# Value products one moment later, row counts summed ahead of the shares, and block means made behind the first weights

**Trace summary.** The page is one execution under the profiler, slowest core; times in us unless marked ns, Lnnn a source line. Parts: engine busy times, 40 slices in busy tenths (PEclk is TensorE's granted clock), DMA queues, the critical chain, the costliest instruction groups (busy, mean ns, idle before and its releaser), DMA issues.

```text
span 1008.5 us, 20247 instructions
## 1 busy us (share of the span) xinstructions
PE 861.0 (85%) x7356; PEld 649.9 (64%) x7356; DVE 656.5 (65%) x1203; ACT 586.5 (58%) x853; POOL 355.0 (35%) x629
## 2 busy tenths in 40 slices
PE   4678999889899867888851599999999999999990
PEld 2233333433333436777741499999999999999990
DVE  3776655778544645777747677667676766757633
ACT  1357787466778425777631367565665756666543
POOL 2555433454422222333210504443434344343321
PEclk9899999999999988999985599999999999999995
DMA  9321231222200100000006466757666575776416
GB/s 279 64 43 37 38 44 32 44 38 51 45 17 17 32 16 2 2 22 22 22 2 234 164 213 187 238 167 234 199 209 223 177 233 178 233 204 194 146 22 177
DMA packets 87735, 113.41 MB, mean 112 GB/s; under 512 B 57963, under 2 KB 77112, under 8 KB 78840
## 3 DMA queue, kind: packets, MB, share of 16 engines
q1 hardware_dynamic: 78840, 100.52, 32.6%
q0 software_dynamic: 8832, 12.06, 6.5%
HBM read 87.53 MB, written 12.45 MB: 99 GB/s over the span
## 4 chain that ended last, share of the span: by engine, by line
PE 70%; DVE 11%; ACT 9%; issue 5%; DMA 4%; POOL 1%; SPq 1%; DVEq 0%; ACTq 0%; POOLq 0%
PE PS L1642 13%; PE PS L1644 13%; PE PS L1643 13%; PE PS L1466 6%; PE PS L1376 5%; PE PS L1443 4%; ACT PF L661 3%; PE PS L1437 2%; ACT CPT L683 2%; PE PS L1515 2%; PE PS L1538 2%; DVE CLG L1066 2%; PE PS L1550 2%; PE PS L1396 2%; PE PS L1339 2%
## 5 line engine op out<-in xcount | busy, mean ns | idle before, releaser
L661 ACT ACTIVATE PF<-PS 128x1024 f32<-128x1024 f32 x190 | 185.5, 1024 | 62.3 <-PE PS L1443 62.0
L1642 PE MATMUL PS<-XH,WH 128*128 128x256 f32 x736 | 212.5, 289 | 1.7 <-DVE XL L1264 1.4
L1644 PE MATMUL PS<-XH,WL 128*128 128x256 f32 x736 | 210.3, 286 | 0.0
L1643 PE MATMUL PS<-XL,WH 128*128 128x256 f32 x736 | 210.3, 286 | 0.0
L1260 DVE TENSOR_TENSOR WL<-RAWW,WH 128x2048 fp32r<-128x2048 f32 x69 | 157.8, 2288 | 28.3 <-ACT WH L767 28.3
L1642 PEld LDWEIGHTS PS<-XH,WH 128*128 128x128 f32 x736 | 143.1, 194 | 2.3 <-DVE XL L1264 1.8
L1643 PEld LDWEIGHTS PS<-XL,WH 128*128 128x128 f32 x736 | 143.3, 195 | 0.0
L1644 PEld LDWEIGHTS PS<-XH,WL 128*128 128x128 f32 x736 | 143.1, 194 | 0.0
L767 ACT CAST WH<-RAWW 128x2048 fp32r<-128x2048 f32 x69 | 131.4, 1904 | 16.4 <-DMA RAWW<-in_experts 16.4
L613 POOL DMA_INDIRECT YA<-EO,NOW x46 | 90.8, 1975 | 131.0 <-DMA YA<-EO,NOW 70.8
L778 ACT ACTIVATE SG<-PS 128x512 f32<-128x512 f32 x92 | 55.2, 599 | 117.6 <-PE PS L1644 116.7
(11 more groups left out here) (205 smaller groups left out, 1478.3 us busy)
## 6 DMA issues: line engine op xcount, KB each, us to landing
RAWW<-in_experts SPq DMA_DIRECT2D x69, 1024.0 KB, 5.0
XD<-X SPq DMA_DIRECT2D x4, 512.0 KB, 2.9
YA<-X SPq DMA_DIRECT2D x4, 512.0 KB, 5.3
X<-YA SPq DMA_DIRECT2D x8, 256.0 KB, 4.5
out<-X SPq DMA_DIRECT2D x8, 256.0 KB, 2.1
X<-in_x SPq DMA_DIRECT2D x1, 1024.0 KB, 7.8
hide<-in_hides SPq DMA_DIRECT2D x1, 800.0 KB, 6.4
X<-in_x SPq DMA_DIRECT2D x1, 768.0 KB, 8.2
```

Of the source, the lines that this page charges most:

```text
L661: act.activation(PF[:, n % GSLOTS], ps_s[:, n % GBANKS].rearrange("p e n -> p (e n)"), ACT.Exp, scale=SCALE).then_inc(s_gexp, 1)
L1642: pe.matmul(into, hs, hm, start=start, stop=False, skip_group_check=True)
L1643: pe.matmul(into, hs, lm, start=False, stop=False, skip_group_check=True)
L1644: return pe.matmul(into, ls, hm, start=False, stop=stop, skip_group_check=True)
```

**Starting point.**

- time, median of 3 runs: 1011.19 us (1010.97 to 1013.88)
- the profiled execution: 1010.34 us, span 1008.5 us
- PE busy: 861.0 us (85% of the span)
- DVE busy: 656.5 us (65%)
- ACT busy: 586.5 us (58%)
- POOL busy: 355.0 us (35%)
- PE busy in 50 to 350 us (self-attention): 273.5 us
- PE busy in 532 to 565 us (routing): 5.95 us, granted clock 0.50
- DVE busy in 532 to 565 us: 28.0 us
- PE busy in 565 to 980 us (blocks): 410.5 us

**Computes.**

```python
# self-attention, global and then local
probs = jax.nn.softmax(scores, axis=-1)
return jnp.einsum('bhqk,bhkd->bhqd', probs, v)
...
# experts
topk_p, topk_i = jax.lax.top_k(probs, TOP_K)
topk_p = topk_p / topk_p.sum(axis=-1, keepdims=True)
for e, gw, uw, dw in experts:
    sel = topk_i == e
    mask = sel.any(axis=-1)
    w_tok = (topk_p * sel).sum(axis=-1)
    cnt = mask.sum()
    mean_w = w_tok.sum() / max(cnt, 1)      # one weight per expert
    h = silu(xf @ gw.T) * (xf @ uw.T)
    out = out + mask[:, None] * (h @ dw.T) * mean_w
```

**Modification.** The value products of a unit move from the moment of its last half to the next one, ahead of the scores there, and `TILE_END` moves along by one moment. In the routing, the sum of both choices is made before the difference of the maxima, and PE sums the counts from it as soon as it is there; the shares are summed by a matmul of their own, into bank 6, which the means read directly. The targets and the means move behind the first block's weights on DVE, and ACT's wait for the means moves behind its first block.

```diff
-MOMENTS += [(LAST_STEP + 1, None, None)] * 3
+MOMENTS += [(LAST_STEP + 1, None, None)] * 4
...
-TILE_END = {HALF_MOMENT[LAST_HALF[LAST_UNIT[tile]]]: j for j, tile in enumerate(TILES)}
+VALUES = {HALF_MOMENT[LAST_HALF[n]] + 1: n for n in range(len(UNITS))}
+TILE_END = {HALF_MOMENT[LAST_HALF[LAST_UNIT[tile]]] + 1: j for j, tile in enumerate(TILES)}
...
+        NCOUNTS = 12
...
-            act.wait_ge(s_route, 12)
+            act.wait_ge(s_route, NCOUNTS + 1)
...
-            act.wait_ge(s_mean, 6)
             expert_block(0, 0, first=True)
+            act.wait_ge(s_mean, 6)
...
+            then(dve.tensor_tensor(SW[:, :, 0:E], rt["one1"][:], rt["one2"][:], ALU.add))
+            assert count[0] == NCOUNTS
             then(dve.tensor_tensor(rc["d"][:], rc["m2"][:], rc["m1"][:], ALU.subtract))
-            then(dve.tensor_tensor(SW[:, :, 0:E], rt["one1"][:], rt["one2"][:], ALU.add))
...
-            then(dve.tensor_copy(TOT[:].rearrange("p t e -> p (t e)"), PS[:, 3, 0:NT * 2 * E]))
+            then(dve.tensor_copy(TOT[:].rearrange("p t e -> p (t e)"), PS[:, 3, 0:NT * E]))
...
             then(dve.tensor_copy(SOURCE[:], inv["token"][:]))
-            then(dve.tensor_scalar(inv["none"][:], inv["of"][:], float(P), None, ALU.is_lt))
-            then(dve.tensor_tensor(inv["spare"][:], inv["none"][:], spare, ALU.mult))
-            then(dve.tensor_tensor(TARGET[:], inv["token"][:], inv["spare"][:], ALU.add))
...
-                then_mean(dve.tensor_reduce(re["sumw"][:], TOT[:, :, E:2 * E].rearrange("p t e -> p e t"), AX.X, ALU.add))
+                dve.wait_ge(s_tot, 2)
+                then_mean(dve.tensor_reduce(re["sumw"][:], PS[:, 6, 0:NT * E].rearrange("p (t e) -> p e t", e=E), AX.X, ALU.add))
...
-            block_means()
...
             low_weights(0, 0, 1)
             low_rows(0, 0)
             low_weights(0, 0, 2)
+            then(dve.tensor_scalar(inv["none"][:], inv["of"][:], float(P), None, ALU.is_lt))
+            then(dve.tensor_tensor(inv["spare"][:], inv["none"][:], spare, ALU.mult))
+            then(dve.tensor_tensor(TARGET[:], inv["token"][:], inv["spare"][:], ALU.add))
+            block_means()
             expert_block(0, 0)
...
             for m, (s, half, k) in enumerate(MOMENTS):
+                if m in VALUES:
+                    values(VALUES[m])
                 for n in SCORES.get(m, ()):
                     scores(n)
-                if half is not None and half == LAST_HALF[HALVES[half][0]]:
-                    values(HALVES[half][0])
...
+            pe.wait_ge(s_route, NCOUNTS)
+            pe.matmul(PS[:, 3, 0:NT * E], ONES[:], SW[:, :, 0:E], start=True, stop=True)
+            pe.matmul(PS[:, 4, 0:NT * E], before, SW[:, :, 0:E], start=True, stop=True).then_inc(s_tot, 1)
             pe.wait_ge(s_route, NSHARES)
-            pe.matmul(PS[:, 3, 0:NT * 2 * E], ONES[:], SW[:].rearrange("p t e -> p (t e)"), start=True, stop=True)
-            pe.matmul(PS[:, 4, 0:NT * E], before, SW[:, :, 0:E], start=True, stop=True).then_inc(s_tot, 1)
+            pe.matmul(PS[:, 6, 0:NT * E], ONES[:], SW[:, :, E:2 * E], start=True, stop=True).then_inc(s_tot, 1)
```

More of the change, by code:

```diff
@@ L132, in build_decoder @@
         re = {n: sb(f"re_{n}", [P, E]) for n in ("cnt", "sumw", "nb", "bba", "bbb", "end", "one", "inv", "mean")}
-        TOT = sb("TOT", [P, NT, 2 * E])
+        TOT = sb("TOT", [P, NT, E])
         LEB = sb("LEB", [P, NBLK, E])
@@ L799, in _ @@
             high_rows(0, 0)
+            expert_block(0, 0, first=True)
             act.wait_ge(s_mean, 6)
-            expert_block(0, 0, first=True)
             with act.Fori(0, NBLK // 2 - 1) as j:
@@ L1166, in _ @@
             dve.wait_ge(s_tot, 1)
-            then(dve.tensor_copy(TOT[:].rearrange("p t e -> p (t e)"), PS[:, 3, 0:NT * 2 * E]))
+            then(dve.tensor_copy(TOT[:].rearrange("p t e -> p (t e)"), PS[:, 3, 0:NT * E]))
             dve.memset(rt["pfa"][:, 0:1, :], 0.0)
-            then(dve.tensor_copy(rt["pfa"][:, 1:NT, :], TOT[:, 0:NT - 1, 0:E]))
+            then(dve.tensor_copy(rt["pfa"][:, 1:NT, :], TOT[:, 0:NT - 1, :]))
             a, b = rt["pfa"], rt["pfb"]
@@ L1176, in _ @@
             then(dve.tensor_tensor(rt["t1"][:], a[:], PS[:, 4, 0:NT * E].rearrange("p (t e) -> p t e", e=E), ALU.add))
-            then(dve.tensor_tensor(re["cnt"][:], a[:, NT - 1, :], TOT[:, NT - 1, 0:E], ALU.add))
+            then(dve.tensor_tensor(re["cnt"][:], a[:, NT - 1, :], TOT[:, NT - 1, :], ALU.add))
             then(dve.tensor_tensor(GTJ[:], re["cnt"][:].unsqueeze(2).to_broadcast([P, E, NJ]),
@@ L1228, in _ @@
             assert count[0] == NSOURCE
-            then(dve.tensor_scalar(inv["none"][:], inv["of"][:], float(P), None, ALU.is_lt))
-            then(dve.tensor_tensor(inv["spare"][:], inv["none"][:], spare, ALU.mult))
-            then(dve.tensor_tensor(TARGET[:], inv["token"][:], inv["spare"][:], ALU.add))
-            assert count[0] == NROUTE
             def block_means():
@@ L1287, in _ @@
             low_weights(0, 0, 2)
+            then(dve.tensor_scalar(inv["none"][:], inv["of"][:], float(P), None, ALU.is_lt))
+            then(dve.tensor_tensor(inv["spare"][:], inv["none"][:], spare, ALU.mult))
+            then(dve.tensor_tensor(TARGET[:], inv["token"][:], inv["spare"][:], ALU.add))
+            assert count[0] == NROUTE
+            block_means()
             expert_block(0, 0)
```

**Estimate beforehand.** PE was taken as busiest through attention and almost never idle in expert blocks, DVE's chain as setting routing time. From 1011.2 us, 1.1 for routing and first block and 1.5 for attention gave 1008.6 us, range 1004.6 to 1012.4.

**After the run.** New time over old: 0.9933, so faster.

| | before | after |
|---|---|---|
| time, median of 6 runs | 1011.37 us (1010.31 to 1013.88) | 1004.17 us (1001.45 to 1007.36) |
| ratio | | 0.9933, 95% interval 0.9914 to 0.9951 |
| profiled execution | 1010.34 us, span 1008.5 us | 1007.36 us, span 1005.5 us |
| third to 29th copy of a tile's output (attention) | 67.68 to 334.18: 266.5 us | 68.33 to 328.98: 260.7 us |
| last logits copied, first reduction of the routing | 531.34 | 527.86 |

The kernel became 7.2 us faster by the medians, 5 to 9 us by the ratio. The profiled execution is the longest of the six of after and shows 3.0 us of it in its span: its granted clock from 30 to 68 us was 0.79 against 0.91 before, and 0.76 against 0.80 from 365 to 400 us.

The account below looks back on a forecast made before the run.

Parts of the forecast that it names:

- the term for attention: Attention: value products behind the rest of their moment gain 1.5 us of 4.1 us waited for exponentials.
- The fear of later turns: Attention: later turns of tiles could open waits, adding 2 us in the strongest way to a slower time.
- Summing the counts ahead of the shares: Routing: DVE's 1.81 us wait on PE disappears and a halved copy loses about 0.1, gaining 1.9 us.
- means behind the first weights: First two blocks: first rows' transposes come about 1.4 us later, not 1.9 earlier; second block gets 2.5 us back.
- long subtractions under POOL's first gather: First block: DVE's long subtractions run under POOL's first gather, so two issues cost some 2.3 us more.
- contention with the next weights: First block: the next block's weights, requested earlier, meet the first gather's rows, costing 1 us.
- a wait of PE in the second block that vanishes: Second block: of PE's 2.91 us wait before the transposes, 2.5 us come back.
- routing and blocks together: Routing and first block: together gain about 1.1 us.

**Why the prediction was wrong: attention was counted by the wrong waits.**

**Main cause.** Most of the gain of 7.2 us (ratio 0.9933, 0.9914 to 0.9951) was made in self-attention by the value products that stand one moment (one step of the static schedule) later, together with the copies and turns behind them. With that part alone the kernel ran at 0.9948 of the time before (0.9927 to 0.9970), which is 5.3 us by the ratio and 4.0 by the medians (1006.26 against 1010.24 us). A stretch of attention of 266.5 us took 260.7 us in each of three kernels that have it: the changed one, the one with this part alone, and the changed one with the block means put back ahead of the first weights.

**The step that failed** is the term for attention, put at 1.5 us. The forecast took the 4.1 us that value products had waited for exponentials as all that there was to gain and counted 1.5 of them. Even that was too little, as this wait fell by 2.3 us, to 1.8. And two larger waits were put at nothing: PE waited 8.8 us ahead of scores for the exponentials that free their bank of PSUM, and that fell to 6.0; and its turns waited 6.9 us for DVE's copies, and that fell to 3.3 (all from 0 to 425 us; other waits grew, and all together fell by 4.7 us). Two timelines show how, before and with the attention part alone (the rows of PE and ACT):

```profile
251.62 1.06 PE L1466 MATMUL PS<-PF,VF 128*32 128x512 f32 x8
...
252.61 1.56 PE L1376 MATMUL PS<-W,XT 128*128 128x384 f32 x4
...
254.21 0.48 ACT L646 COPY RAW<-PS 128x384 f32<-128x384 f32 x1 [2.05 <-PE PS L1376]
...
255.29 1.92 ACT L661 ACTIVATE PF<-PS 128x1024 f32<-128x1024 f32 x2
...
256.36 0.39 PE L1443 MATMUL PS<-QT,KT 64*128 64x256 f16 x4 [1.64 <-ACT PF L661]
```

```profile
245.14 1.56 PE L1377 MATMUL PS<-W,XT 128*128 128x384 f32 x4
...
246.74 0.48 ACT L647 COPY RAW<-PS 128x384 f32<-128x384 f32 x1 [1.06 <-PE PS L1377]
246.85 1.06 PE L1467 MATMUL PS<-PF,VF 128*32 128x512 f32 x8
...
248.88 0.39 PE L1444 MATMUL PS<-QT,KT 64*128 64x256 f16 x4 [0.65 <-ACT PF L662]
```

Before, PE did its value product first and then the projection; ACT had to copy and square the projection ahead of the next exponential, and PE stood 1.64 us. After, the projection goes first, so ACT's wait for it is 1.06 us instead of 2.05, and the value product of 1.06 us fills PE while ACT copies: the wait is 0.65 us. The product is work with its inputs ready, kept for the gap. The stretch has two such waits of 1.64 us, and both became 0.65: 2.0 us of the 2.8. With the products alone moved they are 0.65 too, with the turns alone moved 1.64. So this mechanism is shown for 2.0 of the 5.8 us; the rest is spread over other waits and 1.5 us less of PE's busy time, and was not taken apart.

**The fear of later turns** was right of the turns alone and wrong of the change: the forecast thought that they could open waits. By themselves they made the kernel slower (1015.00 against 1009.50 us, ratio 1.0042, 1.0027 to 1.0058). But the products alone later bring little (0.9984, 0.9967 to 1.0001), and both together 0.9948. So the two belong together. What the products lose without the turns is in part seen: DVE's copy of a tile's output then stands in the same moment as the product, DVE waits 29.5 us there in the stretch against 9.8 with both moved, and PE's turns wait 4.8 us for these copies from 0 to 425 us instead of 3.5. DVE's wait is not itself the loss, as its wait ahead of the division behind the turn shrinks by as much (4.3 against 23.4 us). The stretch took 262.9 us instead of 260.7, in an execution 5.2 us below the median of its kernel; where the other executions lose the rest stays open.

**Right: the routing.** Summing the counts ahead of the shares was put at 1.9 us; the chain from the first reduction to the addresses fell by 1.6 us (26.78 to 25.14), and by as much with this part alone, whose total (0.9984, 0.9960 to 1.0008) can't be told from no change. The rest is that the sum of both choices now stands ahead of the maxima's difference, and DVE waits 0.35 us for ACT's exponential, which that sum used to cover.

**Half right: means behind the first weights.** The forecast had long subtractions under POOL's first gather, contention with the next weights, and a wait of PE in the second block that vanishes. All three appear, and each is larger. The first rows were turned 12.2 us behind the addresses instead of 5.6, 6.5 us more, where 3.3 more had been forecast. Two parts make it.

- On POOL the forecast had two issues longer by 2.3 us (its own rows, 1.21 and 2.51 us, give 1.3 for each and so 2.6). Only the first issue grew, from 1.21 to 2.32 us; the second took 0.97 us in both. But POOL's copy of the addresses ahead of them, which the forecast did not have, took 2.31 us instead of 0.20. Together 3.2 us.
- The rows were turned 5.1 us behind the end of the last issue instead of 1.8, 3.3 us more, where the forecast had 1. In these 5.1 us DMA moved 280 GB/s on average, 0.90 MB of the next block's weights and 0.52 MB of rows, as POOL had issued the second block's gather as well, which before it did only behind the first rows. Weights and second gather were not tried apart, so which of them holds up the rows is not shown.

Against that, the second block's transposes no longer wait (2.9 us). With that pause, PE's clock was granted in full from 572 us but fell to half from 575.5 to 579; without it the clock was full from 572 us on. The other traces show the same: behind the pause the five other kernels that have it ran at half clock, for 3.4 us in four and 6.8 us in one, and the kernel with the means alone moved has neither pause nor half clock there. From the first rows turned to the third block's it took 20.5 us, against 25.95 with the targets and means put back in the changed kernel: 5.5 us given back, where the forecast had 2.5.

From the addresses to the last block's rows it took 386.8 us against 385.1 before and 385.8 with the means put back in the changed kernel: a loss of 1.0 to 1.7 us, where the forecast had 3.3 lost and 2.5 given back, 0.8. That the net is so near is luck, as both sides were much too small. Alone on the kernel before, this part measured 1.0023 (0.9999 to 1.0047); taken out of the changed kernel it left 0.9926 (0.9901 to 0.9950) beside 0.9933. It brought nothing that can be measured, and routing and blocks together gave about 0 in the trace instead of the 1.1 us forecast.

The Trainium skill, "SBUF — State Buffer", section "Who interferes with whom", says that a DVE instruction with two SBUF inputs contends with a GpSimd instruction that reads SBUF, that such contention is an exclusive lock, and that the order of issue decides who blocks. The trace agrees: the copy of 2.31 us began 0.03 us behind a pair of subtractions of 4.50 us and ended 0.05 us behind the first of them, which took 2.29.

**What to carry to other kernels.**

In a queue that runs in order, keep work whose inputs are ready (here 1.06 us of value products) behind the step that another engine waits for, so that it fills the gap while that engine answers; look for the gain also in the waits of the instructions around it, not only in those of the one that is moved. Move its consumers on other in-order engines by the same distance: here the products without them brought 0.9984, with them 0.9948. Before small DVE work is pushed off a critical path, ask what long instruction will take its place and what it blocks: a wait of 1.8 us saved on DVE shortened the path by 1.6, but starting a 4.50 us pair of subtractions under the first gather cost 6.5 us and gave 5.5 back.

**What was not expected of the hardware.**

- A POOL copy of 128x2 words took 0.20 us beside small DVE operations and 2.31 us beside a subtraction of 2.29 us with both inputs in SBUF.
- Rows gathered by POOL, 0.26 MB, were used 1.8 us behind the end of their last issue when the DMA queues held nothing else, and 5.1 us behind it while weights of 2 MB and the next gather were in flight.
- In the second block PE's clock was back at full (2.4 GHz) for good about 7 us sooner (572 us instead of 579) when its pause of 2.9 us fell away: PE was busy all of 570 to 575 us after, and 2.09 of 5 us before.
- With the turns alone moved, the granted clock was 0.72 from 213 to 219 us, behind a wait of PE of 2.29 us. With products and turns moved, a wait of 1.73 us ahead of the same projection was followed by full clock.
